# Routed blocks of a mixture of experts: four PSUM banks for the first product, two for the second, and two places for the first weight chunk

### Which function is being tuned?

```python
# x: 8192 tokens x 2048; 8 experts, 2 per token, hidden size 1408
scores = xf @ gate_w.T + gate_b + bias
top_scores, top_idx = jax.lax.top_k(scores, TOP_K)
gates = jax.nn.softmax(top_scores, axis=-1)
comb = jnp.sum(jax.nn.one_hot(top_idx, E) * gates[..., None], axis=1)
h = jax.nn.silu(jnp.einsum('td,ehd->teh', xf, w1) + b1)
y = jnp.einsum('teh,edh->ted', h, w2) + b2
out = jnp.einsum('ted,te->td', y, comb)     # added to the residual x
```

### What was edited?

- The first product takes turns over banks 0 to 3, so that a group waits for the eviction four groups back (two before). The second takes turns over banks 4 and 5 and waits for the eviction two groups back (four before).
- Chunk 0 has two places, by the parity of the block. Its load for block b+2 is issued where the load of chunk 0 for b+1 was, and the one for block 1 before the blocks begin. It has its own row indices: nothing is moved where the expert is that of block b-2 (before: that of b-1). VectorE makes them once, ahead of the blocks.
- The scatter of b-1 follows that load, and chunks 1 to 7 of b+1 come after it, as before.

```diff
--- before.py
+++ after.py
@@ -183,8 +183,11 @@
             return NDT * 128 * (HTG[i][1] - HTG[i][0])
         return NHT * 512
 
-    def wslot(i):
-        return ARENA[:, SLOT_AT[i]:SLOT_AT[i] + chunk_elems(i)]
+    FIRST_AT = (SLOT_AT[0], 24576)
+
+    def wslot(b, i):
+        o = FIRST_AT[b % 2] if i == 0 else SLOT_AT[i]
+        return ARENA[:, o:o + chunk_elems(i)]
 
     def chunk_dram(i):
         return w1b[i] if i < 4 else w2b[i - 4]
@@ -235,6 +238,8 @@
     one8 = late[:, 640:648]
     b1x = late[:, 648:648 + NHT * NE].rearrange("p (h e) -> p h e", e=NE)
     b1o = late[:, 736:736 + NBLK * NHT]
+    w0_at = late[:, 576:576 + NBLK]
+    w0_ix = late_i[:, 1136:1136 + NBLK]
     row_ix = late_i[:, 1024:1024 + NBLK]
     w_ix = late_i[:, 1048:1048 + NBLK]
     mrec = late_i[:, 1088:1088 + 2 * NBLK]
@@ -320,6 +325,7 @@
     b2_in = sem("b2_in")
     xg_in = [sem("xg_in0"), sem("xg_in1")]
     w_in = [sem("w_in%d" % i) for i in range(8)]
+    w_first_in = [sem("w_first_in0"), sem("w_first_in1")]
     w_next_in = [sem("w_next_in%d" % i) for i in range(8)]
     t_done = sem("t_done")
     t_out = sem("t_out")
@@ -339,6 +345,8 @@
     def wait_chunk_in(E, b, i):
         if b == 0:
             E.wait_ge(w_in[i], 16)
+        elif i == 0:
+            E.wait_ge(w_first_in[b % 2], 16 * ((b + 1) // 2))
         else:
             E.wait_ge(w_next_in[i], 16 * b)
 
@@ -370,7 +378,7 @@
                         ).then_inc(xr_in[tt], 16)
 
         def load_chunk(i):
-            E.dma_start(out=wslot(i), in_=chunk_dram(i)[0:128, :]).then_inc(w_in[i], 16)
+            E.dma_start(out=wslot(0, i), in_=chunk_dram(i)[0:128, :]).then_inc(w_in[i], 16)
 
         for tt in range(XRING):
             E.wait_ge(q_done, 4 * (tt // 2) + 4)
@@ -465,10 +473,19 @@
                 in_offset=bass.IndirectOffsetOnAxis(ap=row_ids(b), axis=0),
                 bounds_check=last_tok, oob_is_err=False).then_inc(xg_in[b % 2], 16)
 
+        def load_first(b):
+            if b >= 2:
+                wait_chunk_used(E, b - 2, 0)
+            E.indirect_dma_start(
+                out=wslot(b, 0), out_offset=None, in_=chunk_dram(0),
+                in_offset=bass.IndirectOffsetOnAxis(ap=w0_ix[:, b:b + 1], axis=0),
+                bounds_check=last_row, oob_is_err=False
+                ).then_inc(w_first_in[b % 2], 16)
+
         def load_chunk(b, i):
             wait_chunk_used(E, b - 1, i)
             E.indirect_dma_start(
-                out=wslot(i), out_offset=None, in_=chunk_dram(i),
+                out=wslot(b, i), out_offset=None, in_=chunk_dram(i),
                 in_offset=bass.IndirectOffsetOnAxis(ap=w_ix[:, b:b + 1], axis=0),
                 bounds_check=last_row, oob_is_err=False
                 ).then_inc(w_next_in[i], 16)
@@ -491,6 +508,7 @@
             gather_map(b)
         E.wait_ge(prefix_done, NTT)
         gather_tokens(1)
+        load_first(1)
         for tt in range(NTT):
             E.wait_ge(x2_stored[tt], 16)
         for b in range(NBLK):
@@ -499,12 +517,13 @@
                 gather_tokens(b + 2)
             if b + 4 < NBLK:
                 gather_map(b + 4)
-            for i in range(8):
-                if b + 1 < NBLK:
-                    E.wait_ge(w_in[i], 16)
+            if b + 2 < NBLK:
+                load_first(b + 2)
+            if b >= 1:
+                scatter_rows(b - 1)
+            if b + 1 < NBLK:
+                for i in range(1, 8):
                     load_chunk(b + 1, i)
-                if i == 0 and b >= 1:
-                    scatter_rows(b - 1)
         scatter_rows(NBLK - 1)
 
     def vector_program(E):
@@ -696,6 +715,9 @@
         then_wait(E.reduce_sum(first_of, lo3, axis=AX.X))
         E.tensor_tensor(again[:, 1:NBLK], exp_of[:, 1:NBLK], exp_of[:, 0:NBLK - 1],
                         ALU.is_equal)
+        E.tensor_tensor(sq8.rearrange("p j e -> p (j e)")[:, 2:NBLK], exp_of[:, 2:NBLK],
+                        exp_of[:, 0:NBLK - 2], ALU.is_equal)
+        E.tensor_scalar(w0_at, exp_of, 128.0, widc, ALU.mult, ALU.add)
         E.tensor_scalar(w_at, exp_of, 128.0, widc, ALU.mult, ALU.add)
         then_wait(E.scalar_tensor_tensor(row_at, exp_of, TOK * MAPW / 2.0, rowc,
                                          ALU.mult, ALU.add))
@@ -703,6 +725,10 @@
                                ALU.mult, ALU.add)
         then_wait(E.scalar_tensor_tensor(w_at[:, 1:NBLK], again[:, 1:NBLK], NE * 128.0,
                                          w_at[:, 1:NBLK], ALU.mult, ALU.add))
+        then_wait(E.scalar_tensor_tensor(w0_at[:, 2:NBLK],
+                                         sq8.rearrange("p j e -> p (j e)")[:, 2:NBLK],
+                                         NE * 128.0, w0_at[:, 2:NBLK], ALU.mult, ALU.add))
+        E.tensor_copy(w0_ix, w0_at)
         E.tensor_copy(row_ix, row_at)
         E.tensor_copy(w_ix, w_at).then_inc(over_ready, 1)
 
@@ -734,7 +760,7 @@
             for c in range(4):
                 i = 4 * b + c
                 E.wait_ge(y_done, i + 1)
-                E.tensor_scalar(y_slot(b)[:, 512 * c:512 * c + 512], bank(2 + i % 4),
+                E.tensor_scalar(y_slot(b)[:, 512 * c:512 * c + 512], bank(4 + i % 2),
                                 row_gates(b), None, ALU.mult).then_inc(y_out, 1)
 
     def scalar_program(E):
@@ -812,7 +838,7 @@
                 E.wait_ge(h_done, NHT * b + ht + 1)
                 if b >= 2 and ht == 0:
                     E.wait_ge(y_done, 4 * (b - 1))
-                E.activation(hT(b, ht), bank((NHT * b + ht) % 2)[:, 0:128], AF.Silu,
+                E.activation(hT(b, ht), bank((NHT * b + ht) % 4)[:, 0:128], AF.Silu,
                              bias=b1o[:, NHT * b + ht:NHT * b + ht + 1]).then_inc(h_out, 1)
             if b + 1 < NBLK:
                 gathered_out(b + 1)
@@ -1011,13 +1037,13 @@
             E.wait_ge(t_out, 2 * b + 2)
             for g, (h0, h1) in enumerate(HTG):
                 wait_chunk_in(E, b, g)
-                w = wslot(g).rearrange("p (d f) -> p d f", d=NDT)
+                w = wslot(b, g).rearrange("p (d f) -> p d f", d=NDT)
                 for ht in range(h0, h1):
                     i = NHT * b + ht
-                    if i >= 2:
-                        E.wait_ge(h_out, i - 1)
+                    if i >= 4:
+                        E.wait_ge(h_out, i - 3)
                     for dt in range(NDT):
-                        op = E.matmul(bank(i % 2)[:, 0:128],
+                        op = E.matmul(bank(i % 4)[:, 0:128],
                                       w[:, dt, 128 * (ht - h0):128 * (ht - h0) + 128],
                                       xgT(b, dt), start=(dt == 0), stop=(dt == NDT - 1))
                     op.then_inc(h_done, 1)
@@ -1027,14 +1053,14 @@
             E.wait_ge(h_out, NHT * (b + 1))
             for c in range(4):
                 wait_chunk_in(E, b, 4 + c)
-                w = wslot(4 + c)
+                w = wslot(b, 4 + c)
                 i = 4 * b + c
-                if i >= 4:
-                    E.wait_ge(y_out, i - 3)
-                E.matmul(bank(2 + i % 4), expert_row(b),
+                if i >= 2:
+                    E.wait_ge(y_out, i - 1)
+                E.matmul(bank(4 + i % 2), expert_row(b),
                          b2_sb[:, 512 * c:512 * c + 512], start=True, stop=False)
                 for ht in range(NHT):
-                    op = E.matmul(bank(2 + i % 4), hT(b, ht),
+                    op = E.matmul(bank(4 + i % 2), hT(b, ht),
                                   w[:, 512 * ht:512 * ht + 512],
                                   start=False, stop=(ht == NHT - 1))
                 op.then_inc(y_done, 1)
```

### What does the profiler show before the change?

How to read it: one execution, slowest core, us unless ns; L and a number is a source line. 1 busy time by engine, 2 the same in 40 slices (tenths; PEclk the granted TensorE clock), 3 DMA queues, 4 the chain that set the end, 5 groups by cost and what they waited for, 6 DMA issues and landing times.

```text
span 2889.7 us, 42950 instructions; the slowest of 8 cores (2831.6 to 2889.7 us)
## 1 busy us (share of the span) xinstructions
PE 2686.7 (93%) x17348; PEld 1417.6 (49%) x17348; DVE 748.0 (26%) x1532; ACT 431.5 (15%) x763; POOL 351.6 (12%) x354
## 2 busy tenths in 40 slices
PE   3999999989999999999999999999998588888888
PEld 1444444434444444444444444444544456556555
DVE  3323232222232323222232323112246111111111
ACT  0111111001111111111011111101213212122221
POOL 0000000000000000000000000000033344434442
PEclk8899999999999999999999999999999799999999
DMA  9965746955756656646657554095065368858630
GB/s 197 184 94 80 117 67 99 145 95 86 111 86 91 95 93 90 103 72 106 93 81 109 96 77 70 15 147 102 16 207 165 106 193 261 267 160 296 192 68 4
DMA packets 56166, 341.85 MB, mean 118 GB/s; under 512 B 26190, under 2 KB 26446, under 8 KB 29782
## 3 DMA queue, kind: packets, MB, share of 16 engines
q0 software_dynamic: 40144, 232.97, 46.9%
q1 hardware_dynamic: 15830, 106.14, 12.6%
HBM read 611.17 MB, written 135.27 MB: 258 GB/s over the span
## 4 chain that ended last, share of the span: by engine, by line
PE 91%; DMA 5%; issue 1%; DVE 1%; ACT 1%; another core or an unknown queue 1%; POOLq 0%; POOL 0%; DVEq 0%; ACTq 0%; SPq 0%
PE PS L836 61%; PE PS L1020 9%; PE PS L1037 7%; PE PS L944 4%; PE PS L898 4%; DMA ARENA<-xkv 2%; PE PS L848 2%; DMA ARENA<-w2b,ARENA 2%; PE PS L825 1%; PE PS L830 1%; PE PS L1034 1%; ACT ARENA L815 1%; DVE stats L520 0%; PE PS L1002 0%
## 5 line engine op out<-in xcount | busy, mean ns | idle before, releaser
L836 PE MATMUL PS<-ARENA 128*128 128x512 bf16 x8192 | 1820.8, 380 | 3.8 <-DVE ARENA L538 3.8
L836 PEld LDWEIGHTS PS<-ARENA 128*128 128x128 bf16 x8192 | 792.8, 98 | 919.0 <-issue 19.0
L583 DVE CAST ARENA<-PS 128x512 bf16<-128x512 f32 x256 | 177.0, 691 | 1172.3 <-PE PS L836 1162.5
L1020 PE MATMUL PS<-ARENA 128*128 128x128 bf16 x4048 | 255.6, 225 | 67.8 <-ACT ARENA L815 57.1
L1020 PEld LDWEIGHTS PS<-ARENA 128*128 128x128 bf16 x4048 | 242.8, 101 | 84.1 <-issue 78.6
L765 ACT ACTIVATE ARENA<-PS 128x512 bf16<-128x512 f32 x256 | 151.3, 593 | 607.3 <-PE PS L836 603.8
L1037 PE MATMUL PS<-ARENA 128*128 128x512 bf16 x1012 | 234.4, 380 | 0.0
L737 DVE TENSOR_SCALAR ARENA<-PS,ARENA 128x512 f32<-128x512 f32 x92 | 69.1, 751 | 533.4 <-PE PS L1037 515.7
L520 DVE BATCH_NORM_STATS2 stats<-ARENA 128x6 f32<-128x512 f32 x288 | 177.4, 678 | 48.2 <-DMA ARENA<-xkv 46.5
L743 ACT ACTIVATE stats<-stats,eps_sb 128x1 f32<-128x1 f32 x72 | 21.2, 294 | 1102.8 <-DVE stats L522 1102.7
L815 ACT ACTIVATE ARENA<-PS,ARENA 128x128 bf16<-128x128 f32 x253 | 89.6, 367 | 465.7 <-PE PS L1020 435.5
(11 more groups left out here) (115 smaller groups left out, 946.2 us busy)
## 6 DMA issues: line engine op xcount, KB each, us to landing
ARENA<-xkv SPq DMA_DIRECT2D x72, 1024.0 KB, 6.3
w2b<-w2g POOLq DMA_DIRECT2D x32, 1408.0 KB, 17.7
w1b<-w1g POOLq DMA_DIRECT2D x24, 1536.0 KB, 16.5
ARENA<-wk POOLq DMA_DIRECT2D x4, 2048.0 KB, 67.9
ARENA<-wv POOLq DMA_DIRECT2D x4, 2048.0 KB, 82.1
w1b<-w1g POOLq DMA_DIRECT2D x8, 1024.0 KB, 13.4
ARENA<-wq POOLq DMA_DIRECT2D x4, 2048.0 KB, 15.6
ARENA<-wo POOLq DMA_DIRECT2D x4, 2048.0 KB, 15.5
```

Of the source, the lines that this page charges most:

```text
L583: E.tensor_copy(v_slot(i)[:, :, 0:128], bank(t).rearrange("p (q e) -> p q e", q=4)).then_inc(v_out, 1)
L836: op = E.matmul(bank(t), lnT(q // 4, dt, 128 * t, 128), w[:, 512 * dt:512 * dt + 512], start=(dt == 0), stop=(dt == NDT - 1))
L1020: op = E.matmul(bank(i % 2)[:, 0:128], w[:, dt, 128 * (ht - h0):128 * (ht - h0) + 128], xgT(b, dt), start=(dt == 0), stop=(dt == NDT - 1))
```

### How long did it take before?

| | |
|---|---|
| time, median of 3 runs | 2876.1 us (2872.05 to 2877.65) |
| the profiled execution's own time | 2891.3 us |
| its span (core 1, the slowest) | 2889.7 us |
| spans of cores 0 to 3 (die 0) | 2883.5, 2889.7, 2860.7, 2872.5 us |
| spans of cores 4 to 7 (die 1) | 2839.3, 2843.5, 2842.6, 2831.6 us |
| median granted clock, die 0 and die 1 | 0.977, 0.977 |
| core 1, TensorE busy | 2686.7 us (93%) |
| core 1, first product (L1020), busy | 255.6 us in 4,048 matmuls |
| core 1, second product (L1037), busy | 234.4 us in 1,012 matmuls |
| core 1, first to last matmul of the first product | 2270.8 to 2867.0 us |

### What happened to the run time?

Run time went down by 0.5%.

The changed kernel takes 2869.7 us (median of 21 runs). Against runs of the kernel before on the same chips, which have a median of 2887.2 us, the ratio is 0.995, with a 95% interval of 0.9926 to 0.9974: some 14 us faster, where 32 us had been forecast, and the time lies above the forecast range of 2829 to 2863 us. (Each kernel has executions in which the cores of a die run at a lower granted clock and tens to hundreds of microseconds longer; they are in these medians, and left out of the ratio and of all that follows.) In the profiled execution (2873.6 us) the slowest core is core 1 again, and its span went from 2889.7 to 2872.0 us. The median of die 0 went from 2878.0 to 2859.7 us, that of die 1 from 2841.0 to 2849.8 us: the half that set the end became faster, the other one slower.

The account below looks back on a forecast made before the run. The prediction took die 0's slowest core to set the end, its TensorE waiting for late ScalarE in the first product. 48 us gained less 16 given back to weights is 32 us off 2876.1: 2844 us, range 2829 to 2863.

Parts of the forecast that it names:

- Four banks hide 48 of the 57.1 us: First product, slowest core of die 0: four banks leave three groups of slack, removing 48 of 57.1 us of ScalarE waits.
- The second product loses nothing with two banks: Second product, slowest core: two banks cost nothing, since no wait for VectorE stands among its profiled waits.
- 16 us of the gain go back to waits for weights: Faster die 0 outruns its transfers: some 20 us of weight waits in place of 4.0, so 16 us given back.
- The early first chunk counts 0, since it moves its bytes mostly while the queue is idle: Chunk 0 load: removes its own wait, adds about 1.5 MB per expert change, mostly while the queue idles; counted 0.
- The way to a slower kernel: Doubled first chunks delay all cores at expert changes, one us per block; with unhidden ScalarE stalls about 2885 us; slower 0.05.

### Why the prediction named the right mechanism and was wrong on the size

The forecast was 2844 us (2829 to 2863 us), the sum of 48 us gained and 16 us given back; the measured time was 2869.7 us. The main cause of the measured outcome: with four banks TensorE no longer waits for ScalarE in the first product (57.1 us before, none after, on the slowest core), but it then meets weights that are not there yet, and waits for them 34.6 us where it waited 4.0 us. The change took 60.6 us of waits for ScalarE off that core, gave back 30.6 us to weights and 11.4 us to gaps inside the first product, and the span went from 2889.7 to 2872.0 us.

- **"Four banks hide 48 of the 57.1 us": near.** Of the waits for ScalarE 60.6 us went, but not all of their time: TensorE's unexplained gaps grew from 8.7 to 20.1 us, which leaves 49.2 us. On the half of the chip that sets the end TensorE is held up as well as ScalarE; that its gaps had been hidden behind the waits for ScalarE is likely, but no run shows it. With weight loads that moved nothing, before and after alike, the spans of the four cores of that half went from 2868.7, 2886.5, 2854.9 and 2868.1 us to 2825.7, 2823.0, 2811.8 and 2826.8 us. So where weights are no limit the change is worth 41 to 43 us on three of them, and 63.5 us on one, from one execution of each kernel. The Trainium skill, page "Perfetto Trace Analysis", section "Optimizing Tensor Performance", asks that independent groups take turns over different PSUM banks so that evictions overlap the next group. This trace agrees, and adds that two banks were too few here: ScalarE needed 0.37 us for a group that took TensorE 1.05 us, but TensorE waited up to 3.6 us for it.
- **"The second product loses nothing with two banks": right.** Its waits for VectorE on the slowest core are 0.9 us, and 4.0 us at most on the others of die 0. The matmuls of the second product took 242.0 us on the slowest core and not 234.4 us, but that goes with the waits for weights: with weight loads that moved nothing they took 234.4 us on two banks too.
- **"16 us of the gain go back to waits for weights": the term that was mis-sized.** It was 30.6 us on core 1. The prediction took the 35 us of waits of a die 1 core as a picture of what die 0 would see, and then set 20 us without a reason for the difference; it was 34.6 us on core 1, and 29.5 to 33.3 us on the others of die 0. With the banks changed alone, and no byte more moved, the four cores whose ScalarE is late had 17.6 to 38.9 us of them. That kernel took 0.9928 of the time of before (0.9899 to 0.9957), and the median of those four cores went from 2874.6 to 2855.3 us: 19 us were kept of the 41 us and more that the change is worth where weights are no limit.
- **"The early first chunk counts 0, since it moves its bytes mostly while the queue is idle": wrong on the cores that wait for weights.** The second place moved 12.57 MB more on core 1, and the queue was not idle where it went: on a core of die 1 the share of DMA went from 0.93 to 1.01 in the stretch from 2532 to 2559 us, and from 0.86 to 1.01 from 2586 to 2613 us. On that core the wait between chunk 0 and chunk 1 grew to 7.2 us from at most 2.5 us, and all waits for `w1` chunks from 13.0 to 27.6 us. Behind the longest of them the granted clock was 0.50 for about 5 us, and 1.00 behind a wait of 1.40 us at the same place before. With this half of the change alone, the median core without late ScalarE took 2839.5 us and not 2829.9 us. With the early load issued behind the block's other loads, the long waits were gone, but the waits for `w1` chunks came to 19.4 to 29.0 us in sum on the four cores without late ScalarE. What it costs the slowest core within the whole change is not settled: the waits for weights on the four cores whose ScalarE is late are 29.5 to 34.6 us with it and 17.6 to 38.9 us without (on two chips), and the intervals of the two ratios, 0.995 and 0.9928, overlap.
- **The way to a slower kernel** (doubled first chunks ahead of chunks needed sooner, about one us in each block): the mechanism was there, but at 9.6 us over all blocks, and mostly on the half that does not set the end. In the profile after, the slowest core with a late ScalarE ends at 2872.0 us and the slowest of the others at 2852.6 us, so it did not turn the sign.
- **Not foreseen: why ScalarE is late.** The prediction took its lateness as given. It does not come from the weights' traffic: with weight loads that are issued but move nothing TensorE still waits 45.0 to 59.9 us for it. That falls to 12.0 to 28.6 us when the 8 indirect DMAs for weights per block are not issued at all, which also takes 25,344 packets from the queue. And with the early load of chunk 0 put behind the last `w2` load, so that GpSimd issues five indirect DMAs in a row, the kernel took 1.0115 of before (1.0066 to 1.0164), with 60.3 us of gaps inside TensorE's first product on one core, and its matmuls 39 us longer, at a lower granted clock. Whether it is GpSimd's issuing or the queue's work on the packets that delays TensorE and ScalarE, by what path, and why on one half of the chip alone, no run shows.

The Trainium skill, page "DMA: Bandwidth & Descriptors", section "Bandwidth", says that each of two cores that stream from one HBM domain gets about half of its bandwidth, near 358 GB/s. The traces agree roughly: in stretches of 27 us in which the share of DMA is 1, cores 1 and 5 moved between 285 and 391 GB/s, so in some of them more than that. How much the other core of a domain moved in the same stretch is not compared here.

### What carries over to other kernels?

A wait that is removed from the engine that sets the end uncovers the next limit in the same stretch; look at a core that does not have the first wait (here one of the other die) and take off what it shows in full, not in part: here 34.6 us came where it showed 34.9 us. A prefetch that adds bytes to a stream of loads can only pay where that stream is idle, which the share of DMA in windows of a block's length tells, and not the mean over the kernel. And how GpSimd's indirect DMAs are spread over a block can count as much as what they move: here five behind one another cost more than the whole change had gained.

### What did the runs show of the hardware that was not expected?

- On one half of the chip (cores 0 to 3 in the profiles of before and after, cores 4 to 7 on both chips of the experiments) ScalarE stands still for up to 4 us at the start of a block (4.11 us with five indirect DMAs in a row) and TensorE gets through 1 to 5 matmuls at a time, with gaps of 0.3 to 0.5 us, during or shortly after GpSimd's issues of indirect DMAs; the other half, with the same program and the same mean clock (0.977 in the profile before), runs the 176 matmuls of a block's first product in one stretch of 9.99 us where it has no weights to wait for.
- Indirect DMAs whose rows are all out of bounds still take 0.99 us of GpSimd and 144 packets of the queue each, and that half of the chip is held up as with real ones: the kernel before took 2888.0 us with eight of them per block and 2823.5 us without them.
- A wait of TensorE can cost twice: after 7.2 us without work it ran at a granted clock of 0.50 (1.2 GHz) for about 5 us, and 106 matmuls took 82 ns each where they take 57 ns at a clock of 1.00 (2.4 GHz).
